# A six-layer linear-attention encoder: a new step order on all engines, values spread by GpSimd, running states by a scan

## The chip, the cores and the metric

The kernel runs on the 8 cores of one Trainium2 chip, each core with one sequence of 1024 tokens and no traffic between them. The metric is the device time in microseconds of the slowest core, as the median of several runs. A core has TensorE (PE in the profile, its weight loads apart as PEld), VectorE (DVE), ScalarE (ACT), GpSimd (POOL) and SyncE (SP, which here only issues DMAs).

## The reference

```python
xn = layernorm(x)                                 # x: (8, 1024, 128), one sequence a core
out = x + encoder(xn) + quantised_linear(xn)
# encoder: 6 layers, 16 heads of 8, 16 features a head, model 128, feed-forward 512
q, k, v = h@Wq+bq, h@Wk+bk, h@Wv+bv               # per head
phi(y) = [exp(u-n), exp(-u-n)] / 4;  u = y@omega / 8**.25, n = |y|**2 / (2*sqrt(8))
num_i = sum_{j<=i} (phi(q_i).phi(k_j)) v_j        # causal linear attention, running key-value states
den_i = sum_{j<=i}  phi(q_i).phi(k_j)
h1 = layernorm(h + (num/(den+1e-6))@Wo + bo)*g1 + be1
h  = layernorm(h1 + relu(h1@W1+bf1)@W2 + bf2)*g2 + be2
```

## The kernel before, in words

A sequence is 4 blocks of 256 tokens (`NB = 4`); a unit is one block in one layer, so there are `U = 24` units. The kernel is a software pipeline of 28 steps (`for g in steps`). In one step, unit `g.f` is projected to queries, keys and values and turned into features, the unit before it (`g.a`) goes through attention, the one before that (`g.b`) through the first norm and the up projection, and the oldest (`g.c`) through the down projection and the second norm; `g.pre` normalises an input block. Every engine has its own instruction list, written out by hand; lists meet only at semaphores (`ck.wait(name, unit, per, k)`), and an engine that waits holds up all that stands behind it in its list.

On PE a step runs: `keys_values(a)` L432 (products of keys and values for 8 subchunks of 32 tokens, into PSUM bank B), `project_out(b)` L471, `feed_down(c, 0)` L502, `scores(a, 0)` L410, `feed_down(c, 1)`, `project(f)` L362, `scores(a, 1)`, `values_in(f)` L394, `logits(f)` L378 (key half, then query half), the transposition of z1(b) L488, `attend_states(a)` L446, two `transpose_keys(f)` L402, `attend(a)` L456, four `hidden(b, k)` L491, the transposition of z2(c) L488. On ACT: squares and copies of the projection L601 and L602, key features L624, h1 of unit b L655, query features L632 and L633, four `hide(b, k)` L638 (relu), x of unit c L676. On DVE: `add_states(a)` (8 additions L728, then the masked spread L733), `add_rest(b)` L762, statistics, `add_hidden(c)` L772, `mask_scores(a)` L712, z1 (L703), `store_values(f)` L783, `rest_of_h1(b)` L874, z2 (L703), two `store_keys(f)` L864, `divide(a)` L743 to L752. On POOL: reciprocal deviations L976 and L978, then hs L1036 and h1 L1040, xs L1048 and x_tok L1052, x_lo L1003.

`keys_values(a)` waits for `att_ready(a-1)`, since `divide` reads bank B, and bank B takes the key-value products next. Three banks G go round in a ring, in the order of the list in L260: each tenant waits for the readers of the tenant three places before it (`freed`). The other products share the score banks X.

Of the kernel before, what the change touches and what calls it, by code (L numbers as in the profile page):

```python
# [45 lines left out]
D1 = D + 1  # L46
FF = 512
# [16 lines left out]
C_OM = C_STATE + 4 * D1  # L64
# [30 lines left out]
SCORE_TENANTS = ("kt0", "kt1", "z1", "h0")  # L95


def build(nc, x, weights_in, vectors, rows, bo_first, be2_last, wq_t, wscale, bias, const, out):
# [3 lines left out]
    with ExitStack() as ctx:  # L102
# [3 lines left out]
        def sem(name):  # L106
# [35 lines left out]
        ktok = sb("ktok", [P, NG, T])  # L142
        vbd = sb("vbd", [P, 2, CH, H, SUB * D1])
        pw = sb("pw", [P, 4, SCORES])
        cum = sb("cum", [P, NB, NH, 4 * D1])
        st = sb("st", [P, NH, NG, 4 * D1])
# [41 lines left out]
            coef_ready bias_summed e_bias_ready e_masked_ready warmed vbd_set cum_set  # L188
            stats0 mv0 vep0 rstd0 z0_ready z0_transposed x0_dim x0_tok
            projected squares_ready copies_ready logits_ready k_features q_features q_masked v_projected v_stored  # L190
            k_transposed ktok_stored scores_ready pw_ready kv_ready state_added state_ready
# [12 lines left out]
        class Clock:  # L204
# [8 lines left out]

            def wait_state(self, u, k):

                if u >= 0:
                    self.eng.wait_ge(s["state_added"], (NB * NH - 1) * (u // NB) + NH * (u % NB) + k)

        def state_adds(u):
            return NH - (u % NB == NB - 1)  # L220

        class Step:
# [15 lines left out]
            def quant(self, k):  # L238
# [11 lines left out]
                 "ff": [("t2_ready", 1, 1)], "v": [("v_stored", SUB, SUB)],  # L250
                 "h1": [("relu_ready", 4, 2)], "h2": [("relu_ready", 4, 3)], "h3": [("relu_ready", 4, 4)],
# [5 lines left out]
        for g in steps:  # L257
            warm_start = g.i if g.i == -2 else None
            warm_ff, warm_hidden = (g.i if n else None for n in WARM_FILL.get(g.i, (0, 0)))
            for what, u in (("warm_start", warm_start), ("wo", g.b if g.b != U - 1 else None), ("ff", g.c), ("qk", g.f), ("warm_ff", warm_ff), ("v", g.f),  # L260
                            ("l0", g.f), ("l1", g.f), ("eT", g.quant(2)), ("wo", g.a if g.closing else None),
                            ("h1", g.b), ("h2", g.b), ("h3", g.b),
                            ("warm_hidden", warm_hidden), ("e", g.quant(2)), ("x0", g.pre), ("warm_x0", warm_start)):
# [54 lines left out]
        def _(pe):  # L318
# [59 lines left out]
            def logits(f):  # L378

                to = [bank("l0", f), bank("l1", f)]  # L380
                ck.wait("squares_ready", f, 1, 1)
                ck.wait("copies_ready", f, 1, 1)
                pe.wait_ge(s["coef_ready"], 2 * (f // NB + 1))
                half = [slice(0, HALF), slice(HALF, P)]
                for j in (1, 0):
                    for g in range(NG):
                        mm(to[g][:, j * T:(j + 1) * T], coef[half[g], f // NB, j, :], lin[half[g], j, :], start=True, stop=False,  # L387
                           tile_position=(HALF * g, 0), skip_group_check=True)
                    for g in range(NG):
                        last = mm(to[g][:, j * T:(j + 1) * T], cst[half[g], C_NEG:C_NEG + P], sq[half[g], j, :], start=False, stop=True,  # L390
                                  tile_position=(HALF * g, 0), skip_group_check=True)
                last.then_inc(s["logits_ready"], 1)
# [9 lines left out]
            def transpose_keys(f, g):  # L402

                ck.wait("k_features", f, 2, g + 1)
                to = score_bank(("kt0", "kt1")[g], f, f - 1)
                for n in range(CH):
# [125 lines left out]
            for g in steps:  # L532
                e = g.quant(2)
                if g.a is not None:
                    keys_values(g.a)
# [612 lines left out]
```

## Time and profile before

| | |
|---|---|
| median of 3 runs | 368.58 us (367.37 to 368.94) |
| the profiled execution's own time | 370.3 us |
| its span (slowest core, 7) | 368.5 us; the cores 363.3 to 368.5 us |
| busy share of the span | PE 89%, PEld 73%, DVE 81%, ACT 50%, POOL 43% |
| chain of work that ended last | PE 60%, DVE 17%, "issue" 12%, ACT 8% |
| granted TensorE clock | 0.977 of full speed; 1.00 from 40 to 340 us |

Reading it: a timeline row gives start, duration, engine, line, operation and count. Matmuls overlap their neighbours by a few hundredths of a microsecond, so the length of a PE phase is taken from its start to the start of the next phase. "issue" is time in which an engine waited for nothing that the profile shows. The first `keys_values` starts at 20.54 us, the last at 340.53 us; steps between 52.62 and 327.61 us hold all four units.

### The profile page before, as it was taken

How to read it: one execution, taken by the hardware profiler on the slowest of the kernel's cores; microseconds unless marked ns; L12 is line 12 of the kernel's file. 1: busy time of each engine (PE TensorE's matmuls, PEld its weight loads, DVE VectorE, ACT ScalarE, POOL GpSimd, SP SyncE). 2: the span in 40 equal slices, each digit the busy share in tenths (PEclk: the TensorE clock that was granted, in tenths of full speed). 3: DMA queues.
4: the chain of work that ended last, by engine and by line, in shares of the span. 5: the costliest groups of instructions: out<-in, count | busy, mean ns of one | idle time of the engine just before them, and what ended most of it. 6: DMA issues, size and time to landing. Idle time of an engine off the chain costs nothing.

```text
span 368.5 us, 19831 instructions; the slowest of 8 cores (363.3 to 368.5 us)
## 1 busy us (share of the span) xinstructions
PE 328.1 (89%) x8554; PEld 270.7 (73%) x8554; DVE 296.7 (81%) x1004; ACT 185.4 (50%) x450; POOL 158.8 (43%) x261
## 2 busy tenths in 40 slices
PE   3957889999999989999999989999998999999794
PEld 1734768778877868878878878877887877777673
DVE  3453778998888898888888997889899888788756
ACT  2241365475475375475375376376366366266031
POOL 5250234466254363344564255365245455243213
PEclk9896999999999999999999999999999999999879
DMA  7997000000000000000000000000000000000001
GB/s 150 272 282 237 5 4 4 4 4 4 4 4 2 4 5 4 4 4 4 4 4 4 4 4 4 4 4 4 4 5 4 4 4 2 4 4 4 18 3 43
DMA packets 5862, 10.43 MB, mean 28 GB/s; under 512 B 656, under 2 KB 4112, under 8 KB 5776
## 3 DMA queue, kind: packets, MB, share of 16 engines
q1 hardware_dynamic: 5776, 9.17, 9.2%
q8 instruction: 68, 1.11, 1.2%
q14 instruction: 18, 0.15, 0.1%
HBM read 8.64 MB, written 0.52 MB: 25 GB/s over the span
## 4 chain that ended last, share of the span: by engine, by line
PE 60%; DVE 17%; issue 12%; ACT 8%; DMA 1%; POOL 1%; DVEq 0%; SPq 0%; POOLq 0%; ACTq 0%
PE G L508 11%; PE X L427 9%; PE G L387 7%; PE G L390 5%; PE B L442 4%; PE G L398 4%; PE G L478 4%; DVE z L703 3%; DVE ktok L864 3%; PE G L339 3%; PE G L356 2%; ACT h_hi L655 2%; ACT h_dim L655 2%; ACT feat L624 2%; PE G L357 2%
## 5 line engine op out<-in xcount | busy, mean ns | idle before, releaser
L976 POOL TENSOR_TENSOR vep<-mv,cst 128x2 f32<-128x2 f32 x52 | 10.7, 205 | 123.6 <-DVE mv L698 121.4
L601 ACT ACTIVATE sq<-G 128x512 f32<-128x512 f32 x24 | 14.3, 597 | 83.8 <-PE G L360 83.8
L624 ACT ACTIVATE feat<-G,e_bias 128x256 f32<-128x256 f32 x48 | 20.2, 471 | 67.9 <-PE G L390 67.9
L508 PE MATMUL G<-w,relu 128*128 128x128 f32 x384 | 53.0, 281 | 0.0
L427 PE MATMUL X<-qm,feat 32*32 32x64 f32 x3072 | 42.6, 226 | 8.8 <-issue 8.6
L508 PEld LDWEIGHTS G<-w,relu 128*128 128x128 f32 x384 | 46.5, 191 | 3.2 <-issue 1.0
L712 DVE TENSOR_TENSOR pw<-X,cst 128x512 f32<-128x512 f32 x48 | 30.9, 686 | 20.1 <-PE X L427 20.0
L728 DVE TENSOR_TENSOR cum<-cum,B 128x36 f32<-128x36 f32 x186 | 35.6, 191 | 11.3 <-PE B L442 5.5
L427 PEld LDWEIGHTS X<-qm,feat 32*32 32x32 f32 x3072 | 31.8, 103 | 16.9 <-issue 8.9
L783 DVE TENSOR_TENSOR vbd<-G,r 32x256 f32<-32x256 f32 x96 | 39.9, 415 | 3.6 <-PE G L398 1.3
L632 ACT ACTIVATE qm<-G,e_masked 128x256 f32<-128x256 f32 x96 | 41.5, 504 | 0.0
L1003 POOL TENSOR_TENSOR x_lo<-x_dim,x_hi 128x256 fp32r<-128x256 f32 x23 | 16.7, 727 | 50.1 <-ACT x_dim L676 30.3
L978 POOL TENSOR_TENSOR rstd<-vep,cst 128x2 f32<-128x2 f32 x52 | 36.2, 696 | 4.1
L387 PE MATMUL G<-lin,coef 64*128 64x256 f32 x192 | 32.9, 414 | 0.0
L638 ACT ACTIVATE relu<-G,vec 128x256 f32<-128x256 f32 x72 | 30.2, 534 | 0.7 <-PE G L360 0.7
L703 DVE TENSOR_SCALAR z<-t,mv,rstd 128x128 f32<-128x128 f32 x88 | 29.5, 377 | 1.1 <-POOL rstd L978 1.1
L390 PE MATMUL G<-sq,cst 64*128 64x256 f32 x192 | 30.1, 382 | 0.0
L466 PE MATMUL B<-vbd,pw 128*32 128x36 f32 x1536 | 20.4, 203 | 8.1 <-issue 7.2
L466 PEld LDWEIGHTS B<-vbd,pw 128*32 128x32 f32 x1536 | 16.7, 111 | 12.9 <-issue 12.0
L356 PE MATMUL G<-h_hi,up_hi 128*128 128x256 f32 x72 | 21.6, 300 | 4.9 <-ACT feat L633 3.0
L633 ACT ACTIVATE feat<-G,e_bias 128x256 f32<-128x256 f32 x48 | 24.8, 516 | 0.0
L694 DVE BATCH_NORM_STATS2 stats<-t 128x6 f32<-128x128 f32 x96 | 23.2, 284 | 0.9
(105 smaller groups left out, 788.4 us busy)
## 6 DMA issues: line engine op xcount, KB each, us to landing
w<-in_weights SPq DMA_DIRECT2D x6, 576.0 KB, 15.2
r<-in_rows SPq DMA_DIRECT2D x6, 448.0 KB, 13.7
w<-in_weights SPq DMA_DIRECT2D x6, 192.0 KB, 12.0
xin<-in_x SPq DMA_DIRECT2D x4, 128.0 KB, 6.5
result<-x_tok SPq DMA_DIRECT2D x4, 128.0 KB, 1.8
cst<-const_table SPq DMA_DIRECT2D x1, 293.0 KB, 4.5
vec<-in_vectors SPq DMA_DIRECT2D x1, 66.0 KB, 4.2
bo<-in_bo_first SPq DMA_DIRECT2D x1, 64.0 KB, 4.8
```

Of the source, the lines that this page charges most:

```text
L387: mm(to[g][:, j * T:(j + 1) * T], coef[half[g], f // NB, j, :], lin[half[g], j, :], start=True, stop=False, tile_position=(HALF * g, 0), s ...
L390: last = mm(to[g][:, j * T:(j + 1) * T], cst[half[g], C_NEG:C_NEG + P], sq[half[g], j, :], start=False, stop=True, tile_position=(HALF * g ...
L427: last = mm(X[HC * c:HC * (c + 1), row, at:at + 2 * HC].rearrange("p (v t) -> p v t", v=2), feat[row32, a % 2, 1, g, tok], qm[row32, g, :, ...
L466: last = mm(to[:, :, i, :], pw[:, row, at:at + HC], vbd[:, a % 2, n, head, :].rearrange("p (c k) -> p c k", c=SUB), start=False, stop=(i = ...
L508: last = mm(to[:, n * P:(n + 1) * P], relu[:, k, n * P:(n + 1) * P], weights(c, W_2 + k * P), start=(k == 0 and n == 0), stop=(k == FB - 1 ...
L632: act.activation(qm[:, g, e, :], src, ACT.Exp, bias=e_masked[:, e, f // NB, g:g + 1]).then_inc(s["q_masked"], 1)
L638: act.activation(relu[:, k, :], bank_of[("h0", "h1", "h2", "h3")[k], b][:, 0:T], ACT.Relu, bias=vec[:, b // NB, V_BF1 + k:V_BF1 + k + 1]). ...
L703: last = v.tensor_scalar(dst[:, n * P:(n + 1) * P], src[:, n * P:(n + 1) * P], mv[:, i, n, 0:1], rstd[:, i, n:n + 1], ALU.subtract, ALU.mult)
L712: v.tensor_tensor(pw[:, row:row + 2, :].rearrange("p r (a t) -> p r a t", t=HC), X[:, row:row + 2, 0:SCORES].rearrange("p r (a t) -> p r a ...
L728: v.tensor_tensor(dst.rearrange("p (k e) -> p k e", e=D1), cum[:, a % NB, c, :].rearrange("p (k e) -> p k e", e=D1), term, ALU.add).then_i ...
L783: v.tensor_tensor(vbd[part, f % 2, :, :, c * D1:c * D1 + D], bank_of["v", f][part, 0:T].rearrange("p (n h k) -> p n h k", n=CH, h=H), r[pa ...
L978: g_.tensor_tensor(rstd[:, i, :], vep[:, i, :], pow4, ALU.pow).then_inc(s[signal], 1)
```

## The change

The arithmetic stays the same; where and when it is done changes.

- **PE.** A step now runs: `scores(a, 0)`, `project(f)`, `scores(a, 1)`, `feed_down(c, 0)`, key half of `logits(f)`, `feed_down(c, 1)`, z1 transposition, query half of the logits, `attend_states(a)`, `values_in(f)`, `attend(a)`, `hidden(b, 0)`, `transpose_keys(f)` (one for all), `hidden(b, 1)`, z2 transposition, `hidden(b, 2)`, `hidden(b, 3)`, `project_out(a)`, `keys_values(f)`. The last two stood at the head of the next step. In the closing step (a = 23) both attention parts stand before `feed_down`, and `project_out(23)` after the hidden products.
- **ACT.** `hide(c, 2)` and `hide(c, 3)` come first in the next step; then squares and copies, h1, query features of group 0, key features, query features of group 1, `hide(b, 0)`, x of unit c, `hide(b, 1)`.
- **DVE.** `add_rest(b)`, `add_states(a)`, statistics, `mask_scores(a)`, z1, `spread_states(a)`, `add_hidden(c)` and its statistics, `rest_of_h1(b)`, `store_values(f)`, z2, `divide(a)`, `store_keys(f)`. The 8 additions become one small copy of the carried state and one scan over 324 elements; the key-value products are written to PSUM with a step of 9 elements so that the scan finds each running sum in a row, and the spread states are stored with the subchunk innermost, so that `attend_states` reads with a step of 8 elements. `store_values` is one addition on 128 partitions instead of four on 32; `store_keys` one copy of 512 elements instead of two of 256.
- **POOL.** hs comes right after the first reciprocal deviation. New is `spread_values(f)` after the second: four copies of 256 elements on 32 partitions each, SBUF to SBUF, which waits for `v_biased`. Then xs, x_lo, x_tok, h1.
- **Banks.** Second hidden product moves from the ring to a score bank; ring order and `freed` follow the new PE order.

```diff
-SCORE_TENANTS = ("kt0", "kt1", "z1", "h0")
+SCORE_TENANTS = ("kt", "h1", "z1", "h0")
...
+        vtok = sb("vtok", [P, CH, H * D])
...
-        cum = sb("cum", [P, NB, NH, 4 * D1])
-        st = sb("st", [P, NH, NG, 4 * D1])
+        cum = sb("cum", [P, 2, SEQ])
+        keep = sb("keep", [P, SEQ])
+        st = sb("st", [P, 2, NG * 2 * D1, NH])
...
+            for what, u in (("warm_start", warm_start), ("qk", g.f), ("ff", g.c), ("l0", g.f), ("l1", g.f),
+                            ("warm_ff", warm_ff), ("v", g.f), ("eT", g.quant(2)), ("h2", g.b), ("h3", g.b),
+                            ("warm_hidden", warm_hidden), ("e", g.quant(2)), ("x0", g.pre), ("warm_x0", warm_start),
+                            ("wo", g.a)):
...
             def keys_values(a):
...
+                slots = B[:, 0:SEQ].rearrange("p (g v e s) -> p g v e s", g=NG, v=2, e=D1)
...
-                            last = mm(B[32 * t:32 * t + 32, at:at + 2 * SUB * D1], ktok[:, g, n * P + 32 * t:n * P + 32 * t + 32],
-                                      vbd[:, a % 2, n, head:head + 2, :], start=True, stop=True, tile_position=(0, 32 * t))
+                            to = slots[32 * t:32 * t + 32, g, :, :, 1 + n * SUB:1 + (n + 1) * SUB].rearrange("p v e c -> p v c e")
+                            last = mm(to, ktok[:, g, n * P + 32 * t:n * P + 32 * t + 32],
+                                      vbd[:, a % 2, n, head:head + 2, :].rearrange("p v (c e) -> p v c e", c=SUB),
+                                      start=True, stop=True, tile_position=(0, 32 * t))
...
-                           st[half, c, g, :], start=(c == 0), stop=False, tile_position=(HALF * (t % 2), 32 * t), skip_group_check=True)
+                           st[half, :, g * 2 * D1:(g + 1) * 2 * D1, c], start=(c == 0), stop=False, tile_position=(HALF * (t % 2), 32 * t), skip_group_check=True)
...
             def add_states(a):
 
                 ck.wait("kv_ready", a, 1, 1)
+                first = B[:, 0:SEQ].rearrange("p (k s) -> p k s", s=SLOTS)[:, :, 0]
+                if a % NB == 0:
+                    v.memset(first, 0.0).then_inc(s["carry_placed"], 1)
+                else:
+                    v.tensor_copy(first, cum[:, (a - 1) % 2, :].rearrange("p (k s) -> p k s", s=SLOTS)[:, :, NH])\
+                        .then_inc(s["carry_placed"], 1)
+                ck.wait("carry_placed", a, 1, 1)
...
-                for c in range(state_adds(a)):
...
-                    v.tensor_tensor(dst.rearrange("p (k e) -> p k e", e=D1), cum[:, a % NB, c, :].rearrange("p (k e) -> p k e", e=D1),
-                                    term, ALU.add).then_inc(s["state_added"], 1)
...
+                v.tensor_tensor_scan(cum[:, a % 2, :], keep[:, :], B[:, 0:SEQ], 0.0, ALU.mult, ALU.add)\
+                    .then_inc(s["state_summed"], 1)
+
+            def spread_states(a):
...
+                v.tensor_tensor(st[:, :, :, :],
+                                cum[:, a % 2, :].rearrange("p (k s) -> p k s", s=SLOTS)[:, :, 0:NH].unsqueeze(1)
+                                .to_broadcast([P, 2, 4 * D1, NH]),
+                                cst[:, C_STATE:C_STATE + 8 * D1].rearrange("p (t k) -> p t k", t=2).unsqueeze(3)
+                                .to_broadcast([P, 2, 4 * D1, NH]), ALU.mult).then_inc(s["state_ready"], 1)
...
             def store_values(f):
 
                 ck.wait("v_projected", f, 1, 1)
...
-                for c in range(SUB):
-                    part = slice(HC * c, HC * (c + 1))
-                    v.tensor_tensor(vbd[part, f % 2, :, :, c * D1:c * D1 + D],
-                                    bank_of["v", f][part, 0:T].rearrange("p (n h k) -> p n h k", n=CH, h=H),
...
+                v.tensor_tensor(vtok[:, :, :], bank_of["v", f][:, 0:T].rearrange("p (n d) -> p n d", n=CH),
+                                r[:, f // NB, R_BV, :].unsqueeze(1).to_broadcast([P, CH, P]), ALU.add).then_inc(s["v_biased"], 1)
...
-                v.tensor_copy(ktok[:, g, :], bank_of[("kt0", "kt1")[g], f][:, 0:T]).then_inc(s["ktok_stored"], 1)
+                v.tensor_copy(ktok[:, :, :].rearrange("p g t -> p (g t)"), bank_of["kt", f]).then_inc(s["ktok_stored"], 1)
...
+            def spread_values(f):
+
+                ck.wait("v_biased", f, 1, 1)
+                ck.wait("attended", f - 2, 1, 1)
+                for c in range(SUB):
+                    part = slice(HC * c, HC * (c + 1))
+                    if c:
+                        ck.wait("v_stored", f, SUB, c)
+                    g_.tensor_copy(vbd[part, f % 2, :, :, c * D1:c * D1 + D].rearrange("p n h k -> p (n h) k"),
+                       vtok[part, :, :].rearrange("p n (h k) -> p (n h) k", k=D)).then_inc(s["v_stored"], 1)
+                ck.wait("v_stored", f, SUB, SUB)
```

## Rows read from the trace of the kernel before

**Rows 1.** Busy time by stretch: microseconds, busy (instructions) of each engine, clock, DMA.
```profile
52.62:327.61 274.99, 258.71 (x7097) 217.43 (x7097) 240.40 (x802) 153.69 (x375) 130.27 (x209) 1.00 0.02 4
...
190.14:203.56 13.42, 12.90 (x354) 10.80 (x355) 11.71 (x39) 7.92 (x20) 6.63 (x10) 1.00 0.02 4
```

**Rows 2.** Waits of PE over the span: total us, times, longest.
```profile
PE B L442 <- DVE a_tok L748: 4.8, 14, 0.6
PE G L356 <- ACT feat L633: 3.0, 7, 0.6
```

**Rows 3.** Timeline of PE, one step and the next step's first row.
```profile
203.56 0.71 PE L442 MATMUL B<-vbd,ktok 128*32 128x72 f32 x32 [0.32 <-DVE a_tok L748]
204.20 0.71 PE L478 MATMUL G<-w,a_dim 128*128 128x128 f32 x4
204.75 1.06 PE L508 MATMUL G<-w,relu 128*128 128x128 f32 x8
...
207.43 0.37 PE L356 MATMUL G<-x_hi,heads_hi 128*128 128x256 f32 x1
...
208.33 0.85 PE L427 MATMUL X<-qm,feat 32*32 32x64 f32 x64
209.11 0.71 PE L398 MATMUL G<-w,x_dim 128*128 128x128 f32 x4
209.78 0.70 PE L387 MATMUL G<-lin,coef 64*128 64x256 f32 x4
...
211.71 0.44 PE L488 MATMUL X<-cst,z 128*128 128x128 f32 x2
212.07 0.76 PE L453 MATMUL B<-st,feat 64*32 64x36 f32 x64
212.77 0.66 PE L407 MATMUL X<-cst,feat 128*128 128x128 f32 x4
213.35 0.67 PE L466 MATMUL B<-vbd,pw 128*32 128x36 f32 x53
214.70 0.32 PE L466 MATMUL B<-vbd,pw 128*32 128x36 f32 x11 [0.67 <-issue]
214.95 0.39 PE L356 MATMUL X<-h_hi,up_hi 128*128 128x256 f32 x1
...
216.83 0.71 PE L442 MATMUL B<-vbd,ktok 128*32 128x72 f32 x32
```

**Rows 4.** Groups by line on DVE: busy us, mean ns of one, idle before.
```profile
L783 DVE TENSOR_TENSOR vbd<-G,r 32x256 f32<-32x256 f32 x96 | 39.9, 415 | 3.6 <-PE G L398 1.3
L728 DVE TENSOR_TENSOR cum<-cum,B 128x36 f32<-128x36 f32 x186 | 35.6, 191 | 11.3 <-PE B L442 5.5
L712 DVE TENSOR_TENSOR pw<-X,cst 128x512 f32<-128x512 f32 x48 | 30.9, 686 | 20.1 <-PE X L427 20.0
...
L694 DVE BATCH_NORM_STATS2 stats<-t 128x6 f32<-128x128 f32 x96 | 23.2, 284 | 0.9
...
L864 DVE COPY ktok<-X 128x256 f32<-128x256 f32 x48 | 18.2, 420 | 2.2 <-PE X L407 1.5
```

**Rows 5.** Timeline of ACT in one step, key features to first relu.
```profile
198.38 0.84 ACT L624 ACTIVATE feat<-G,e_bias 128x256 f32<-128x256 f32 x2 [2.29 <-PE G L390]
...
202.16 0.54 ACT L638 ACTIVATE relu<-X,vec 128x256 f32<-128x256 f32 x1
```

**Rows 6.** Timeline of DVE, first and last operation of one `divide`.
```profile
202.39 0.18 DVE L743 TENSOR_SCALAR rden<-B 128x32 f32<-128x32 f32 x1
...
203.45 0.45 DVE L752 STREAM_TRANSPOSE a_dim<-a_tok 128x256 f32<-128x256 f32 x1
```

**Rows 7.** Groups by line on POOL.
```profile
L978 POOL TENSOR_TENSOR rstd<-vep,cst 128x2 f32<-128x2 f32 x52 | 36.2, 696 | 4.1
...
L1036 POOL TENSOR_TENSOR hs<-z,r 128x256 f32<-128x256 f32 x24 | 17.6, 732 | 1.2 <-DVE z L703 1.2
```

**Rows 8.** z1 and z2 on DVE, 190 to 245 us: ns min/median/max.
```profile
L703 DVE TENSOR_SCALAR z<-t,mv,rstd x16: 333/338/751, 197.1 to 242.6; 128x128 f32<-128x128 f32 x16
```

More of the change, by code:

```diff
@@ L534, in _ @@
                 if g.a is not None:
-                    keys_values(g.a)
-                if g.b is not None and g.b < U - 1:
-                    project_out(g.b)
-                if g.c is not None:
-                    feed_down(g.c, 0)
-                if g.a is not None:
                     scores(g.a, 0)
-                if g.c is not None and g.b != U - 1:
-                    feed_down(g.c, 1)
                 if g.f is not None:
@@ L574, in _ @@
                 if g.b is not None:
-                    for k in range(FB):
-                        hidden(g.b, k)
+                    hidden(g.b, 0)
+                if g.f is not None:
+                    transpose_keys(g.f)
+                if g.b is not None:
+                    hidden(g.b, 1)
+                if g.more:
+                    transpose_z("z2", g.c, z2, "z2_ready", "z2_transposed")
+                if g.b is not None:
+                    hidden(g.b, 2)
+                    hidden(g.b, 3)
                 keep_warm("warm_hidden", g.i, WARM_FILL.get(g.i, (0, 0))[1])
@@ L585, in _ @@
                         keep_warm("warm_x0", g.i, 1)
+                if g.a is not None:
+                    project_out(g.a)
+                if g.f is not None:
+                    keys_values(g.f)
         @block.scalar
@@ L667, in _ @@
                     ck.wait("ff_down", g.b - 1, 1, 1)
-                    for k in range(FB):
-                        hide(g.b, k)
+                    hide(g.b, 0)
                 if g.more:
@@ L909, in _ @@
                     normalise_input(g.pre)
-                if g.c is not None and g.a is not None:
-                    add_hidden(g.c)
                 if g.a is not None:
@@ L921, in _ @@
                         rest_of_h1(g.b)
+                if g.a is not None:
+                    spread_states(g.a)
+                if g.closing:
+                    divide(g.a)
                 if g.c is not None:
-                    if g.a is None:
-                        add_hidden(g.c)
+                    add_hidden(g.c)
                     ck.wait("t2_ready", g.c, 1, 1)
                     norm_stats(t2, 2, lambda: ck.wait("stats2", g.c, CH, CH), "stats2", "mv2")
+                if g.b is not None and g.b < U - 1:
+                    rest_of_h1(g.b)
                 if g.f is not None:
@@ L930, in _ @@
                     normalise_input(g.pre)
-                if g.closing:
-                    divide(g.a)
-                if g.b is not None and g.b < U - 1:
-                    rest_of_h1(g.b)
                 if g.more:
```

181 lines of the change are left out of this document (85 added, 96 removed).

## Prediction

> **What bounds the kernel now.** I read the busy time by stretch first. Over the 20 full steps PE is busy 258.71 of 274.99 us, DVE 240.40, ACT 153.69, POOL 130.27, at full clock [rows 1]. So PE is nearly, but not quite, the bound: a step lasts 274.99/20 = 13.75 us. The waits of PE say where it stands still: 14 times at `keys_values` for the product of `divide`, 7 times at a hidden product for the last query feature [rows 2].
>
> The timeline of PE gives the rest. The step from 203.56 us lasts 13.27 us. In it `attend` takes 214.95-213.35 = 1.60 us instead of some 0.70 (its twin `attend_states`, with as many records, takes 0.70), because the engine lacked instructions ("issue"). Without that gap the step is 13.27-0.90 = 12.37 us, and nothing in it waits for data [rows 3]. The step before it has no such gap and lasts 13.42 us [rows 1]; so 1.05 us of an ordinary step are waits for data, and a step with a gap hides them behind it. Over 20 steps: 274.99-20*12.37 = 27.6 us lost. I read some 10 gaps of this kind on the same timeline, together about 9 us; the quantised branch adds 0.32 us of PE work in 4 steps, 1.3 us; the remaining 17 us are waits for data. That is what the change can win in these steps.
>
> The cause of the waits is the order. After the logits ACT does key features, h1, query features: 202.16-198.38 = 3.78 us [rows 5], and the last hidden product's bank waits for the last of them. DVE then still has z2, two key copies and `divide` ahead of `keys_values`.
>
> **The new step on PE.** Phase lengths from start to start [rows 3]: one half of the scores 0.78, `project` 0.90, both halves of `feed_down` 207.43-204.75-0.78 = 1.90, a transposition 0.36, logits 1.93, values 0.67, states 0.70, key transposition 0.58, `attend` 0.70, hidden 216.83-214.95-0.36 = 1.52, `project_out` 0.55, `keys_values` 0.64. With t = 0 at `scores(a, 0)` and no waits the new order gives: scores and projection to 2.46, `feed_down` 0 to 3.41, key logits to 4.38, `feed_down` 1 to 5.33, z1 to 5.69, query logits to 6.65, states to 7.35, values to 8.02, `attend` to 8.72, first hidden to 9.10, key transposition to 9.68, second to 10.06, z2 to 10.42, third and fourth to 11.18, `project_out` to 11.73, `keys_values` to 12.37. Now each input against its due time. For a hand-over I add 0.15 us: `a_tok` was done before 203.45, `keys_values` began at 203.56 [rows 3, 6].
>
> **ACT.** h1 can start at 5.8, while PE does the query logits, and ends by 6.75 (two of the ten operations that take 3.78 us). The other eight start at 6.8 and take about 2.9 [rows 5]. The first five are done at 8.6, the key transposition wants them at 9.10; all are done at 9.7, the fourth hidden product wants them at 10.80. Both waits of rows 2 that came through ACT are gone, with 0.4 and 1.0 us in hand. The two relus moved into the next step (about 0.4 us each, by pace of the same operations) are due at 0.78 (the bank of `project`) and 3.4; they are covered by the scores, except where a weight split stands ahead of them, some 0.3 us in 5 steps: 1.5 us in all.
>
> **DVE, head of the step.** Gone: 8 additions at 191 ns [rows 4], 1.5 us. New: a copy of 36 elements, about 0.2 as one such addition, and the scan of 324 elements. At the pace of L712 (686 ns for 512 elements [rows 4]) the scan takes 0.43; the other end is what it replaces, 1.5. I take the middle, 1.0. Between `kv_ready` (0.15) and the masking of the scores, which can't start before 2.6, stand copy, scan and statistics (two of 284 ns and their sums, some 0.7): the scan may take 1.5 us and costs nothing. The price of a slower one would be its excess over that in each step. Masking (1.2) and z1 (0.6) end at 4.4, due 5.2; the spread of the states fills the time until `add_hidden` at 5.5.
>
> The Trainium skill, "DVE: opcode table, instruction layouts, handler registers and perf-mode slots", section 6, has the scan at half throughput, since its feedback costs a bubble an element. By that it would take twice the elementwise 0.35 or so, an estimate of 0.7 to 0.8 us; it still lies inside the gap.
>
> **DVE and POOL, tail of the step.** Four additions of 415 ns become one [rows 4]: -1.25 us. Two key copies of 420 become one of 512 elements, near 0.69: -0.1. Values are in PSUM at 8.02, so `v_biased` comes at 8.6. DVE goes on with z2: two halves of 338 ns, but one half took 751 [rows 8]. I read the long ones as meeting a POOL operation on SBUF, and now four copies of `spread_values` start at that moment: z2 ends at 9.2 or, with one such collision, 9.6. `divide` takes 203.90-202.39 = 1.51 [rows 6]: done at 10.7 to 11.1, due 11.03. `store_keys` ends at 11.35 to 11.75, due 11.58. So the tail costs 0 to 0.2 us; I take 0.1 a step.
>
> `spread_values` is the unseen cost. The nearest row is hs, 732 ns for 256 elements with two inputs [rows 7]. Half of it, 0.37, is the low end for one input. The high end is double, 1.46, if 32 short rows of 8 elements cost as much again; POOL can be that much dearer than the size says, as the power of 2 elements takes 696 [rows 7]. I take 0.5, between the low end and hs, as nearest in kind. With 0.08 for each one's own wait the four end at 8.7+4*0.58 = 11.0; due 11.58. It is hidden up to 0.64 each. Behind it POOL has xs, x_lo (due in `project` of the next step at 13.4), x_tok and h1, four operations of 0.73 and their handshakes: ending at 14.3, that is 1.9 us into the next step, where the reciprocal deviation is due to be asked for at about 2. That fits narrowly; late by a little it eats the 0.8 us in hand at z1.
>
> **The ends.** The first 40 us wait on loads and instructions (both as before); the moved `keys_values` changes nothing there that I can price, 0 to +0.6. In the closing step PE waits for the states before `feed_down`, but a later `project_out` still comes about when it did: 0, between -1.5 and +1.5.
>
> **Sum.** New step: 12.37, gaps 9/20 = 0.45, quantised 0.07, splits 0.07, tail 0.1: 13.06 against 13.75, -0.69 in 20 steps = -13.8. The two full-size steps outside lose only 0.2 to 0.5 to waits: -0.4. Together about -14 against the profiled execution's own 370.3 us, 356. That execution lies 1.7 us above the median of 368.58, so I forecast 354.5 us. Own range 349 (no tail cost, fewer gaps) to 361.
>
> **Rivals.**
> *Strided streams on PE (slower).* `keys_values` now writes each element 9 elements from the last, `attend_states` reads with a step of 8. All streams of before are in runs. The logits' 16 records of 256 columns, two side by side, give 1.93/(8*256) = 0.94 ns a column; at that pace four side by side would need 32*72/4*0.94 = 0.54 of the 0.64 us of `keys_values` and 64*36/4*0.94 = 0.54 of the 0.70 of `attend_states` [rows 3]. So there is little slack: at half pace both take 1.08, +0.82 a step, times 24 is +20, and against -14 the time is 374; at a third of the pace 400. It decides from a slowing of 1.85. For it: PE is the bound. Against: no row shows any effect of a step. Chance 0.12 for slower, 0.05 for a mild slowing that leaves 361 to 366.
> The Trainium skill, "SBUF — State Buffer", section "Door 1: The DMA port swizzle", says that non-contiguous PSUM patterns slow matmuls significantly and that SBUF steps beyond 16 bytes pay at each new line. It names this rival; no row of before bears it out.
> *GpSimd too slow.* From 0.64 us a copy `keys_values` waits; at 0.73 by 0.3 us a step, partly instead of the gaps (361); at 1.0 by 1.4, no gain left (369); at 1.2 by 2.2, 385. Chances 0.07 faster, 0.04 same, 0.06 slower.
> *The gain goes elsewhere.* PE runs closer to its instruction supply, the gaps grow or POOL's long list delays z1: within 0.5% 0.04, slower 0.04.
> *Forecast* 0.58.
>
> So faster 0.58+0.05+0.07 = 0.70, same 0.08, slower 0.22; 0.5% is what a measurement here can tell from no change. The range takes in the forecast, the mild cases, no gain, and half pace: 349 to 374.
>
> **What would show it.** Right: period of `keys_values` 12.4 to 12.6 in steps without a gap, no wait of PE for L633 or `a_tok` above 0.2, `keys_values` still 0.64 and `attend_states` 0.70, four POOL copies of 0.4 to 0.6, a scan below 1.5, DVE busy some 2 us less a step. Wrong: PE waiting at `keys_values` for POOL, those two phases longer, or z1 late behind POOL's reciprocal deviation.

## Result: slower by 2.2%, and the profile after

The changed kernel takes 378.38 us (median of 4 runs, 375.83 to 383.09) against 368.76 (367.37 to 369.54) for the kernel before, run beside it: a ratio of 1.0225, interval 1.0185 to 1.0265. The forecast was 354.5 us, with 349 to 374 as its range. The time is slower, and outside the range. The medians are of all runs, while the ratios leave out runs in which half of the chip was slowed or that lie over 1.5% above the kernel's fastest: one of four here and, below, six of ten of e1_st_runs, two of four of e3_closing, two of five of e4_all and one of ten of e12_gaps_only.

Spans first. The cores now take 367.6 to 375.9 us, where they took 363.3 to 368.5: every core is slower, and they lie 8 us apart. The profiled core is the slowest, core 6. In this view of it, a line is a stretch: its length, then the busy time of PE, PEld, DVE, ACT and POOL, the granted clock, DMA. The stretches are steps, from one `keys_values` to the next, but for the middle one, which is a part of the second step.

```profile
79.30:96.94 17.64, 15.19 (x360) 12.62 (x359) 10.34 (x32) 9.58 (x23) 11.55 (x19) 0.90 0.01 3
178.16:194.03 15.87, 14.76 (x356) 12.33 (x355) 9.27 (x30) 7.74 (x19) 9.34 (x16) 0.89 0.01 3
182.44:185.50 3.06, 3.06 (x14) 2.65 (x15) 2.47 (x5) 0.00 (x0) 1.25 (x2) 0.55 0.00 0
194.03:206.93 12.90, 12.90 (x355) 10.99 (x354) 9.22 (x29) 8.24 (x20) 8.97 (x14) 1.00 0.02 4
304.56:320.24 15.68, 15.68 (x356) 13.07 (x355) 8.92 (x28) 6.67 (x16) 7.05 (x12) 0.78 0.01 2
```

The fourth line is the step as it was meant to be: PE busy from end to end, at full clock, 12.90 us against 13.42 in [rows 1]. The new order did take the waits out. But the forecast asked for 12.4 to 12.6. The three other steps are much longer. They are busy too; what they lack is clock: between 182.44 and 185.50 it is 0.55, so nearly all of this stretch is at the lower level of 1.2 GHz (0.50), and 14 matmuls take 3.06 us. The 20 full steps of core 6 take 281.1 us; those of the eight cores lie between 272.2 and 281.1, with a median of 274.6 (before: 273.4 to 275.0, median 274.1; worked out from the starts of `keys_values`, as all such sums below).

The waits of PE (total, times, longest), where [rows 2] were:

```profile
PE X L427 <- issue: 14.2, 13, 4.5
PE G L480 <- ACT relu L641: 6.7, 5, 1.6
...
PE B L455 <- DVE st L745: 2.6, 1, 2.6
```

Both waits of [rows 2] have gone: no line for `a_tok`, none for a query feature. Three others stand here. `scores` (L427) lacks instructions (4.5 of its 14.2 us fall in the first steps and 2.2 in the closing one); `project_out` (L480) waits for a relu in five steps; `attend_states` (L455) waits for the spread states once, in the closing step.

Now the phases. This is the timeline of PE in the clean step, cut to the first row of some phases, to be read against [rows 3]:

```profile
194.03 0.71 PE L443 MATMUL B<-vbd,ktok 128*32 128x72 f32 x32
194.66 0.85 PE L427 MATMUL X<-qm,feat 32*32 32x64 f32 x64
...
201.66 1.28 PE L455 MATMUL B<-st,feat 64*32 64x36 f32 x64
202.87 0.71 PE L397 MATMUL G<-w,x_dim 128*128 128x128 f32 x4
203.51 0.77 PE L468 MATMUL B<-vbd,pw 128*32 128x36 f32 x64
204.21 0.39 PE L352 MATMUL X<-h_hi,up_hi 128*128 128x256 f32 x1
```

`keys_values` with its stepped output takes 194.66-194.03 = 0.63 us; it took 0.64. `attend_states` with its stepped input takes 202.87-201.66 = 1.21 us; it took 0.70. That is 0.51 of the 0.53 us by which 12.90 stands above the forecast's 12.37. The other phases pass small amounts between them. The groups by line (busy us, mean ns of one, idle before) show the same in their means; before, L453 had 198 ns where L455 has 243.

```profile
L455 PE MATMUL B<-st,feat 64*32 64x36 f32 x1536 | 30.4, 243 | 2.6 <-DVE st L745 2.6
L443 PE MATMUL B<-vbd,ktok 128*32 128x72 f32 x768 | 17.0, 229 | 0.0
L1020 POOL COPY vbd<-vtok 32x256 f32<-32x256 f32 x96 | 40.8, 425 | 37.6 <-DVE vtok L793 33.2
L1048 POOL TENSOR_TENSOR hs<-z,r 128x256 f32<-128x256 f32 x24 | 27.8, 1158 | 37.6 <-DVE z L712 37.6
L738 DVE TENSOR_TENSOR_SCAN cum<-keep,B 128x324 f32<-128x324 f32 x24 | 19.9, 828 | 0.8
L793 DVE TENSOR_TENSOR vtok<-G,r 128x256 f32<-128x256 f32 x24 | 10.2, 425 | 39.1 <-PE G L397 39.1
L745 DVE TENSOR_TENSOR st<-cum,cst 128x576 f32<-128x576 f32 x24 | 18.0, 751 | 0.0
L872 DVE COPY ktok<-X 128x512 f32<-128x512 f32 x24 | 15.8, 657 | 0.4 <-PE X L407 0.3
```

Scan and copies stand about as they were priced: 828 ns for the scan (1.0 taken; the estimate beside it was 0.7 to 0.8), 425 for a copy of values on GpSimd (0.5 taken), 657 for the key copy (0.69 taken). One operation that the forecast left out of this is longer: hs on GpSimd takes 1158 ns, where it took 732 [rows 7]. In an ordinary step it now starts 0.16 us after DVE's spread of the states (751 ns) and runs beside it. In the kernel before the two never met. Nothing on PE waited for it.

Last, the timeline of PE at the places of the new waits: the ring wait at 96.33, a gap in the scores at 182.44, and the closing step from 347.59.

```profile
96.33 0.68 PE L480 MATMUL G<-w,a_dim 128*128 128x128 f32 x4 [1.09 <-ACT relu L641]
...
180.49 0.84 PE L427 MATMUL X<-qm,feat 32*32 32x64 f32 x62
182.44 0.27 PE L427 MATMUL X<-qm,feat 32*32 32x64 f32 x2 [1.11 <-issue]
182.64 2.01 PE L510 MATMUL G<-w,relu 128*128 128x128 f32 x8
...
303.95 0.68 PE L480 MATMUL G<-w,a_dim 128*128 128x128 f32 x4 [1.61 <-ACT relu L641]
...
347.59 1.49 PE L427 MATMUL X<-qm,feat 32*32 32x64 f32 x127
351.26 0.21 PE L427 MATMUL X<-qm,feat 32*32 32x64 f32 x1 [2.18 <-issue]
354.10 1.28 PE L455 MATMUL B<-st,feat 64*32 64x36 f32 x64 [2.63 <-DVE st L745]
```

- *The ring.* In the four quantised steps, and in one early step that normalises an input block, further products stand in the ring of three banks: x0 in the early one, eT and e in the quantised ones. The tenant three places before `project_out`'s is then h2 and no longer v, and PE, at the end of the step, waits for the relu that reads h2. In the four quantised steps that is 1.09, 1.39, 1.09 and 1.61 us.
- *The gaps.* All gaps ("issue") of one core between 50 and 345 us sum to 5.3 to 7.9 us before and 5.4 to 8.1 after: the same sum, elsewhere. They now fall mostly in the second half of the scores. From `keys_values` to there, PE gets 32+64+6+64 matmuls in about 3 us, each with its own weight load.
- *The clock.* It fell behind the gap of 1.11 us, behind the wait of 1.61 and behind a gap of 1.36 in the first step shown (it ends at 83.72). It did not fall behind each of them: behind the ring's waits of 1.09, 1.39 and 1.09 us the next steps of this core took 13.5 to 13.9 us. A fall on core 6 costs about 1.9 to 2.8 us (15.68-12.90 = 2.78 for the last). I count one wherever a core's step is over 1.4 us longer than the shortest of the eight cores in that step. So counted core 6 has three, cores 1, 5 and 7 one each. Core 2 has a smaller one that the count leaves out: behind its ring wait of 1.40 us the clock is 0.50 from 164.17 to 167.58, and the step takes 14.21 us. In the full steps of the kernel before the clock never fell.
- *The closing step.* From the last `keys_values` to the last `project_out` it takes 14.2 to 15.2 us by core, where it took 9.9 to 12.9. From that `keys_values` to the end of the span, medians over the cores, it is 29.3 against 25.2.

### The profile page after: what moved, and what is told of

It is laid out like the page before. It is cut to its first block, busy times and chain, and to the rows that moved or that the text cites. A ratio compares the mean times of both kernels' runs of the same rounds, so it can differ in the third digit from the quotient of the medians.

```text
span 375.9 us, 19646 instructions; the slowest of 8 cores (367.6 to 375.9 us)
## 1 busy us (share of the span) xinstructions
PE 336.9 (90%) x8554; PEld 279.6 (74%) x8554; DVE 246.7 (66%) x771; ACT 191.8 (51%) x450; POOL 210.9 (56%) x357
## 3 DMA queue, kind: packets, MB, share of 16 engines
q8 instruction: 68, 1.11, 1.3%
## 4 chain that ended last, share of the span: by engine, by line
PE 87%; issue 6%; DVE 3%; ACT 2%; DMA 1%; POOL 1%; POOLq 0%; DVEq 0%; ACTq 0%
PE G L510 14%; PE X L427 11%; PE G L385 9%; PE B L455 8%; PE G L388 6%; PE B L468 5%; PE G L352 4%; PE B L443 4%; PE G L397 4%; PE G L480 3%; PE X L407 3%; PE G L356 3%; PE G L353 3%; PE X L490 3%; PE X L352 2%
## 5 line engine op out<-in xcount | busy, mean ns | idle before, releaser
L660 ACT ACTIVATE h_hi<-X,vec 128x256 fp32r<-128x256 f32 x24 | 13.5, 564 | 98.9 <-PE X L490 98.9
L1020 POOL COPY vbd<-vtok 32x256 f32<-32x256 f32 x96 | 40.8, 425 | 37.6 <-DVE vtok L793 33.2
L427 PE MATMUL X<-qm,feat 32*32 32x64 f32 x3072 | 43.8, 228 | 14.2 <-issue 14.2
L983 POOL TENSOR_TENSOR vep<-mv,cst 128x2 f32<-128x2 f32 x52 | 15.5, 298 | 65.6 <-DVE mv L707 65.4
L1048 POOL TENSOR_TENSOR hs<-z,r 128x256 f32<-128x256 f32 x24 | 27.8, 1158 | 37.6 <-DVE z L712 37.6
L427 PEld LDWEIGHTS X<-qm,feat 32*32 32x32 f32 x3072 | 32.7, 104 | 21.1 <-issue 14.8
L635 ACT ACTIVATE qm<-G,e_masked 128x256 f32<-128x256 f32 x96 | 40.9, 489 | 14.5 <-PE G L388 13.4
L793 DVE TENSOR_TENSOR vtok<-G,r 128x256 f32<-128x256 f32 x24 | 10.2, 425 | 39.1 <-PE G L397 39.1
L455 PEld LDWEIGHTS B<-st,feat 64*32 64x32 f32 x1536 | 26.1, 124 | 13.1 <-issue 7.9
L455 PE MATMUL B<-st,feat 64*32 64x36 f32 x1536 | 30.4, 243 | 2.6 <-DVE st L745 2.6
L712 DVE TENSOR_SCALAR z<-t,mv,rstd 128x128 f32<-128x128 f32 x88 | 27.8, 358 | 1.1 <-POOL rstd L985 1.1
L641 ACT ACTIVATE relu<-X,vec 128x256 f32<-128x256 f32 x48 | 22.6, 475 | 4.7 <-PE X L356 3.0
L636 ACT ACTIVATE feat<-G,e_bias 128x256 f32<-128x256 f32 x48 | 23.8, 497 | 0.0
L388 PEld LDWEIGHTS G<-sq,cst 64*128 64x128 f32 x192 | 20.5, 206 | 3.0
```

The costliest lines, as they stand in the source:

```text
L427: last = mm(X[HC * c:HC * (c + 1), row, at:at + 2 * HC].rearrange("p (v t) -> p v t", v=2), feat[row32, a % 2, 1, g, tok], qm[row32, g, :, ...
L455: mm(B[32 * t:32 * t + 32, c * 4 * D1:(c + 1) * 4 * D1].rearrange("p (t k) -> p t k", t=2), feat[half, a % 2, 0, g, HC * c:HC * (c + 1)], ...
L635: act.activation(qm[:, g, e, :], src, ACT.Exp, bias=e_masked[:, e, f // NB, g:g + 1]).then_inc(s["q_masked"], 1)
L636: act.activation(feat[:, f % 2, 0, g, :], src, ACT.Exp, bias=e_bias[:, f // NB, g:g + 1]).then_inc(s["q_features"], 1)
L712: last = v.tensor_scalar(dst[:, n * P:(n + 1) * P], src[:, n * P:(n + 1) * P], mv[:, i, n, 0:1], rstd[:, i, n:n + 1], ALU.subtract, ALU.mult)
L1020: g_.tensor_copy(vbd[part, f % 2, :, :, c * D1:c * D1 + D].rearrange("p n h k -> p (n h) k"), vtok[part, :, :].rearrange("p n (h k) -> p ( ...
```

## The experiments

Each kernel was timed beside the kernel before. Its median in the three sets was 368.75 (set 1: e1 to e4), 369.89 (set 2: e7 to e10) and 370.87 us (set 3: e5, e6, e11, e12). Each edit is on the changed kernel unless another is named.

### Set 1: each suspected cost taken away by itself, then all

**e1_st_runs** stores the states so that `attend_states` reads them in runs; DVE's spread writes with steps instead.

```diff
-        st = sb("st", [P, 2, NG * 2 * D1, NH])
+        st = sb("st", [P, NH, 2, NG * 2 * D1])
...
-  st[half, :, g * 2 * D1:(g + 1) * 2 * D1, c], start=(c == 0), ...
+  st[half, c, :, g * 2 * D1:(g + 1) * 2 * D1], start=(c == 0), ...
...
-                v.tensor_tensor(st[:, :, :, :],
+                v.tensor_tensor(st[:, :, :, :].rearrange("p c t k -> p t k c"),
```

> The changed kernel with one edit: the spread states are stored with the 36 columns of a subchunk in a run, as before, and VectorE writes them with a step instead; attend_states reads runs. Theory A (TensorE pays for the step of 8 elements in its moving operand): attend_states goes from 1.19 back to 0.70 us, an ordinary step from 12.90 to 12.41, the whole by 24 times 0.49 = -11.8 us, near 366.5. Theory B (the phase is long for another reason: its new neighbours, or the products it adds to in bank B now having been written with a step): it stays at 1.19 and the time near 378. VectorE's spread (751 ns) may grow if its own stepped write costs; it has over 1 us in hand.

Measured: 373.34 us (367.81 to 380.72, 10 runs), ratio 1.001 (0.9967 to 1.0052). The groups by line (the last is GpSimd's hs):

```profile
L745 DVE TENSOR_TENSOR st<-cum,cst 128x576 f32<-128x576 f32 x24 | 28.9, 1202 | 0.0
L455 PE MATMUL B<-st,feat 64*32 64x36 f32 x1536 | 18.8, 198 | 3.1 <-DVE st L745 3.1
L1048 POOL TENSOR_TENSOR hs<-z,r 128x256 f32<-128x256 f32 x24 | 35.0, 1460 | 36.9 <-DVE z L712 36.9
```

A record of `attend_states` is back at 198 ns, the clean step at 12.39 us: the stepped read is the cause, in full. DVE pays 451 ns a step for its stepped write and delays nothing on PE in an ordinary step; hs, which runs beside that write, grows by another 302 ns. The time fell by 5 us by the medians and by 8 by the ratios, not by 12. The median core's 20 steps went from 274.6 to 267.3; there were nine clock falls where there had been six, and the gaps of a core sum to 7.2 to 9.8 us.

**e2_quant_bank** takes eT and e out of the ring. They use free halves of other banks: the values' bank, and the score bank of the first hidden product; the waits that this needs are added.

```diff
-  ("warm_ff", warm_ff), ("v", g.f), ("eT", g.quant(2)), ("h2", g.b), ("h3", g.b),
-  ("warm_hidden", warm_hidden), ("e", g.quant(2)), ("x0", g.pre), ...
+  ("warm_ff", warm_ff), ("v", g.f), ("h2", g.b), ("h3", g.b),
+  ("warm_hidden", warm_hidden), ("x0", g.pre), ...
...
+                bank_of["eT", e] = bank_of["v", g.f][:, T:2 * T]
+                bank_of["e", e] = bank_of["h0", g.b][:, T:2 * T]
```

> The changed kernel with one edit: the two products of the quantised branch leave the ring of three banks (one takes the free half of the values' bank, the other of the first hidden product's score bank), so that project_out again follows the values in its bank and not the third hidden product. Theory A (the four long steps wait for a relu through the ring): the waits of 1.1 to 1.6 us at project_out in four steps go, these steps fall from 14.5 to 15.5 us to about 13.3; -5 us, and -2 us more where the wait let the clock fall: near 372. Theory B (the quantised work itself is long, or VectorE is): the steps stay above 14.5.

Measured: 371.31 us (369.03 to 373.64), ratio 1.0074 (1.004 to 1.0109). The quantised steps take 13.3 to 14.6 us (one 16.5, with a fall) where they took 14.5 to 16.1 (one 17.6), and the median core's 20 steps 267.7. The ring is worth about 7 us, more than its 5.2 us of waits, as the falls behind them also went (four left, of six).

**e3_closing** does both `feed_down` phases before the attention parts in the closing step, to cover the wait for the states.

```diff
                 if g.closing:
+                    feed_down(g.c, 0); feed_down(g.c, 1)
                     attend_states(g.a)
                     attend(g.a)
```

(The diff is shown shortened: the same calls are left out further down.)

> The changed kernel with one edit: in the closing step both feed_down parts stand again before the attention parts, so TensorE has 2 us of work while it waits for the states. Theory A (the end got longer by this order): the wait of 2.6 us at attend_states falls below 1 us and the time by 2 us, near 376.5. Theory B (the end is long through the missing instructions and a late project_out): no change beyond 0.5 us.

Measured: 378.98 us (373.64 to 393.36, 4 runs; no ratio). From the last `keys_values` to the end of the span the median core takes 27.9 us instead of 29.3, and the wait of 2.63 us is gone on five cores and 0.6 to 0.7 on three. That is 1.4 us, and the spread of the slowest core's time hides it; the time by itself shows nothing.

**e4_all** is the three together.

> All three edits together. If the three costs are separate they add: -11.8, -6, -2 from 378.4 gives 358.5 us, faster than the kernel before by 10 us, which is what the new order is worth by itself. If removing one only uncovers another wait (the tail on VectorE and GpSimd, or the instruction supply), ordinary steps stay above 12.6 us and the time above 362.

Measured: 362.92 us (358.98 to 386.45, 5 runs), ratio 0.9794 (0.9725 to 0.9863): faster than before. The clean step is 12.40 us, against the 12.37 that the forecast read out of [rows 3]. The 20 full steps take 257.5 to 263.5 us, with a median of 260.8. That is 13.3 less than the 274.1 before, so in these steps the new order is worth what the forecast gave it, 13.8, once the two costs are off its back. What is left is the falls, eight of them, the gaps (6.8 to 9.5 us a core), and the end, 27.8 us from the last `keys_values` where it was 25.2. This is the line of PE's waits that has most of the gaps; 4.1 of its 11.5 us fall in the first steps and 2.2 in the closing one:

```profile
PE X L439 <- issue: 11.5, 11, 4.1
```

### Set 2: the stepped read alone, the gaps, GpSimd, the ends

**e7_before_step** is the kernel *before* with only its states stored as the change stores them; two DVE operations write them.

```diff
-        st = sb("st", [P, NH, NG, 4 * D1])
+        st = sb("st", [P, NG, 4 * D1, NH])
...
-                           st[half, c, g, :], start=(c == 0), ...
+                           st[half, g, :, c], start=(c == 0), ...
```

> The kernel before with one edit: the spread states are stored with the subchunk innermost, so that attend_states reads with a step of 8 elements, as in the changed kernel (VectorE writes them in two operations). Theory A (the step itself costs TensorE 0.49 us a step): attend_states rises from 0.70 to 1.19 us here too; in ordinary steps the wait at the last hidden product, 0.71 us, shrinks by as much and hides it, so the time rises by 0 to 3 us, to 369 to 372. Theory B (only the new order made the phase long): it stays at 0.70.

Measured: 370.75 us (368.77 to 373.44), ratio 1.0042 (1.0004 to 1.008). Groups by line, and two lines of PE's waits:

```profile
L453 PE MATMUL B<-st,feat 64*32 64x36 f32 x1536 | 30.4, 243 | 0.0
...
PE B L442 <- DVE a_tok L748: 3.8, 11, 0.6
```

The record costs 243 ns here too, so the layout alone does it, without the new order. But the kernel loses only 1.5 us of the 12 that 24 phases cost: the hidden products, which waited for the last query feature, start later and wait that much less (2.24 us for the phase become 1.74), and the wait for `a_tok` shrinks. The gaps shrink too: a core has 2.4 to 5.8 us of them, where it had 5.3 to 7.9. Why a slower `attend_states` leaves fewer gaps isn't shown; e1_st_runs is the same thing the other way round. A kernel with data waits pays such a cost out of its waits; the changed one has hardly any left to pay from in its ordinary steps.

**e8_ff_between** is e4_all with `feed_down(c, 0)`, 8 matmuls of 1 us in all, moved between `project` and the second half of the scores, to spread the short instructions.

```diff
                     project(g.f)
+                if g.c is not None:
+                    feed_down(g.c, 0)
                 if g.a is not None:
                     scores(g.a, 1)
-                if g.c is not None:
-                    feed_down(g.c, 0)
```

> The kernel with all three edits (362.9 us), and feed_down 0 moved between the projection and the second half of the scores. The changed order puts key-value products, both halves of the scores and the projection in a row, some 330 short instructions in 3.1 us. Theory A (the gaps in which TensorE lacks instructions come where short instructions crowd): the gaps at the second scores shrink from 0.3 to 1.1 us to less than half, the clock falls less often behind them, and the time falls by 3 to 8 us. Theory B (their number and length follow the whole instruction stream, not the local order): they only move to other phases, with the same sum of 7 to 9 us a core, and the time stays within 2 us; masking comes 1 us later, which may cost 0.1 us a step at z1.

Measured: 357.24 us (356.63 to 359.41), ratio 0.9698 (0.9649 to 0.9746), 5.7 us below e4_all, and by the ratios to the kernel before, as the two ran in different sets, 1%. The gaps of a core sum to 1.9 to 4.9 us (e4_all: 6.8 to 9.5), and no full step has a fall. The cores' 20 steps draw together: 255.9 to 258.9.

**e9_dve_values** is e4_all with the values spread by four DVE additions, as before, and no copies on GpSimd.

> The kernel with all three edits (362.9 us), and the values spread by four VectorE additions as in the kernel before, GpSimd's four copies gone. Theory A (moving them off VectorE is what keeps its tail short): VectorE's tail grows by 1.25 us, its divide and key copy end late, ordinary steps go from 12.40 to about 13.2 us and the time to about 375. Theory B (VectorE had that much slack, the order alone did it): ordinary steps stay below 12.6 us and the time near 363.

Measured: 390.11 us (389.44 to 392.41), ratio 1.059 (1.0537 to 1.0642). The clean step is 13.75 us; PE now waits for DVE at three places:

```profile
PE X L502 <- DVE z L727: 8.7, 19, 1.1
PE G L492 <- DVE a_dim L780: 8.3, 18, 1.1
...
PE G L533 <- DVE vbd L811: 4.9, 4, 1.3
```

So the part of the change that the forecast called its unseen cost, GpSimd's copies, carries it: 1.35 us in a clean step, 27 us over 20. More was lost than the 375 us expected: the waits for z and for the product of `divide` come in nearly every step, one on top of the other, and the clock falls in 18 full steps where it fell in eight. Part of the 1.35 isn't owed to the copies alone: this kernel also has e1_st_runs's stepped write, which keeps DVE busy 0.45 us longer a step than the change as it was made.

**e10_ends** is e4_all with x0 out of the ring too, and `project_out(23)` ahead of the hidden products of the closing step.

```diff
+            bank_of["x0", b] = X[:, 3, T:2 * T]
...
+                if g.closing:
+                    project_out(g.a)
                 if g.b is not None:
                     hidden(g.b, 0)
```

> The kernel with all three edits (362.9 us), and two more: the transposed input blocks leave the ring of banks (one wait of 1.5 us at project_out in an early step), and in the closing step project_out stands again before the hidden products. Expected: from the last key-value product to the last project_out 11 us instead of 13.3, the early wait gone, and with the fall of the clock behind it: -3.5 to -5 us, near 358.5. If the last project_out was not what set the end, only the early wait shows, -1.5.

Measured: 357.02 us (354.77 to 358.67), ratio 0.9677 (0.9622 to 0.9732). The early step goes from 13.5 to 11.5 us, and from the last `keys_values` to the last `project_out` it is 10.6 to 12.2 us, inside the 9.9 to 12.9 of the kernel before. The falls are still there: eight in the full steps.

### Set 3: how the read's cost depends on the step, one line moved, and the best

**e5_step2** and **e6_step4** keep the changed kernel, with 2 or 4 subchunks innermost in the states, so that the moving operand of `attend_states` has a step of 2 or 4 elements (8 or 16 bytes) instead of 8; DVE needs four operations or two for it.

```diff
-        st = sb("st", [P, 2, NG * 2 * D1, NH])
+        st = sb("st", [P, NH // 2, 2, NG * 2 * D1, 2])
```

> The changed kernel with the spread states stored with 2 subchunks innermost, so that attend_states reads with a step of 2 elements (8 bytes); VectorE spreads them in four operations. At a step of 1 its 64 records take 0.70 us, at a step of 8 they take 1.19. Theory A (only a step at which each element is alone in its piece of memory costs): 0.70 us here. Theory B (any step costs): 1.19 us. The Trainium skill, SBUF - State Buffer, section Door 1: The DMA port swizzle, has lines of 16 bytes in SBUF that want two hits each to keep the rate; by that a step of 8 bytes would still be free.

> The changed kernel with 4 subchunks innermost: attend_states reads with a step of 4 elements (16 bytes); VectorE spreads in two operations. Theory A (an element alone in its piece costs, and pieces are no longer than 16 bytes): 1.19 us, as at a step of 8. Theory B (cost grows with the step): between 0.70 and 1.19. Theory C (pieces of 32 bytes): 0.70. By the page named for the step of 2, 16 bytes is the first step that pays.

Measured, one run each: 372.83 and 383.1 us. Their groups by line, e5_step2 first:

```profile
L455 PE MATMUL B<-st,feat 64*32 64x36 f32 x1536 | 18.9, 198 | 2.8 <-DVE st L746 2.8
```
```profile
L455 PE MATMUL B<-st,feat 64*32 64x36 f32 x1536 | 30.0, 242 | 2.7 <-DVE st L746 2.7
```

A step of 8 bytes is free: 198 ns, as in runs. At 16 bytes the whole cost is there, 242, and at 32 it is 243. So the cost sets in between 8 and 16 bytes and doesn't grow from there to 32. The Trainium skill, "SBUF — State Buffer", section "Door 1: The DMA port swizzle", says that SBUF has lines of 16 bytes and wants two accesses to each for full bandwidth: with 4-byte elements a step of two gives two to a line, a step of four gives one. Those rows agree. The same sentences also put the step that is still free at four fp32 elements; read so, they differ from the 242 ns at 16 bytes, and the measurement decides. The same place says that any non-contiguous pattern in PSUM slows matmuls significantly; here the measurement differs, 229 ns a record of `keys_values` with a step of 36 bytes and 229 without, and the measurement decides.

**e12_gaps_only** is the changed kernel with nothing but the line of e8_ff_between moved; the stepped read, the ring and the closing wait stay.

> The changed kernel with one edit: feed_down 0 between the projection and the second half of the scores (in the closing step too); stepped states, the ring and all else as in the change. Theory A (crowded short instructions make the gaps, and gaps of about 1 us let the clock fall on single cores, so the slowest core pays most): gaps sum to under 5 us a core instead of 5.4 to 8.1, falls in the full steps become rarer, -5 us or more: near 372. Theory B (it needs the shorter step of the other edits): within 2 us of 378.

Measured: 368.75 us (366.68 to 372.73, 10 runs), ratio 0.9965 (0.9927 to 1.0003). One phase moved gives 9.6 us against the changed kernel's 378.38. Where from: gaps of a core 1.5 to 4.1 us, their median 3.0 instead of 6.8; a clean step of 12.73, 0.17 shorter; and the slowest core's 20 steps are 271.5 instead of 281.1, since no core has three falls. Falls are not gone, though. There are eight, and six stand right behind the last quantised step, as here on core 7, with its timeline and its stretches:

```profile
293.82 0.68 PE L480 MATMUL G<-w,a_dim 128*128 128x128 f32 x4 [1.60 <-ACT relu L641]
...
297.52 0.42 PE L427 MATMUL X<-qm,feat 32*32 32x64 f32 x3 [1.63 <-issue]
```
```profile
294.43:311.36 16.93, 15.30 (x356) 12.95 (x355) 8.92 (x28) 6.67 (x16) 7.02 (x12) 0.80 0.01 3
```

The ring's wait and a gap stand close together there. Without any wait for the ring but with the crowd (e10_ends) there are eight falls in full steps; with the ring's waits and no crowd (e12) eight; with neither (e11) none. e4_all and e8_ff_between still have the early step's wait of 1.51 us: of e4_all's eight falls two stand behind it, and e8_ff_between has none at all. Both kinds of idle time feed the falls.

**e11_best** is e8_ff_between and e10_ends together.

> All edits that gained, together: states in runs, quantised products and input blocks out of the ring, closing order with feed_down before and project_out ahead of the hidden products, and feed_down 0 between the halves of the scores. The order of the scores gave -5.7 us and the ends -5.9 on top of 362.9; if they add, 351.5 us, at most 353.5. If both took the same falls of the clock, 355.

Measured: 353.2 us (352.81 to 355.09), ratio 0.9562 (0.9506 to 0.9617). It beats both kernels; the cores' spans lie within 2.4 us, 348.6 to 351.0, and the 20 full steps take 257.1 to 259.2.

## Why the prediction was wrong

**The steps that held.** The waits for the product of `divide` and for the query feature are gone; nothing on PE in the clean step waits. The tail is as worked out: `divide` ends 11.4 us into the step and the last copy of values at 11.35, which with `attend_states` 0.5 longer ahead of them is the forecast's 10.7 to 11.1 and, nearly, its 11.0. Scan, copies and key copy were sized within 0.2 us and hidden. DVE is busy 246.7 us instead of 296.7, 2.1 us a step less. The output of `keys_values` costs nothing. The gaps kept their sum. e4_all has the step that the forecast computed. The collision that it feared in the tail didn't come: no half of a z takes over 424 ns on core 6, though the copies run beside some of them, where up to 767 stood before.

**The step that failed first: strided streams.** The forecast had the mechanism as a rival, at 0.12 for a loss and 0.05 for a mild one, and took 0 in the sum because no row of before shows a stepped stream. It then priced the rival for both streams, at half pace, as 0.82 us a step. Only the read pays, 0.51 us a step, or 12 us over 24: 243 ns a record instead of 198. That is no small term beside a gain of 14, and an unknown on the engine that bounds the kernel, with no cover at all, should have stood in the sum with more than nothing.

**The step that was missing: the ring.** The forecast's "quantised 0.07" counts PE's extra work and not the tenants. It did not count three places back from `project_out` with e and eT present. With its falls the ring cost 7 us.

**The ends** were taken as 0, within 1.5. On the median core the closing step costs 4.1 us: its `project_out` did not come "about when it did". The core with the longest end before hid most of this from the slowest core's span.

**The gaps** were taken as a sum, 9 us in 20 steps, and the sum held. What was missed is where they fall and what stands behind them: lumped in the scores, and with the ring's waits, they let the clock fall, three times on core 6.

**The sum again**, for core 6 and 20 steps: forecast 274.99-13.8 = 261.2, measured 281.1, so 19.9 to explain. Stepped read 20*0.51 = 10.2; ring waits 5.2; falls about 7 (2.78 for the one behind 304.56, 15.87-12.90-1.11 = 1.86 for the one behind 182.44, and about 2 for the first, as the other cores took 15.5 to 16.1 for the step that took 17.64). That is 22.4. Against it stand allowances that were not used: 2.0 for the tail, and 1.6 of the 9 for the gaps (core 6 has 7.4 us of them in these steps). 18.8 is explained; the rest, about 1 us, isn't assigned. Outside these steps core 6 lost 0.45 us in the step before the closing one and 0.95 from its last `keys_values` to the end of the span, against core 7 before.

**One rival was mis-summed.** "GpSimd too slow" gives 369 us for copies of 1.0 us and 385 for 1.2. But a wait of 1.4 us in each of 20 steps is 28 us and puts the time near 383, and 2.2 us puts it near 399. This changes nothing here, since a copy took 0.43 us.

**What stays open.** Which idle stretch lets the clock fall and which does not: on core 6 waits of 1.09 (twice) and 1.39 us had no fall behind them, a gap of 1.11 had one; in the kernel before core 4 has a gap of 1.29 us that ends at 131.99, and its clock stays at 1.00 over the next 10 us. So the length of one idle stretch by itself doesn't decide it. Why hs is longer beside the spread isn't shown either, only that it grows with it (1158 ns beside 751, 1460 beside 1202). Why PE lacks instructions where it does is read only from the place and from e8 and e12, where 1 us of long matmuls among the short ones halved the gaps; no run changed the number of short instructions alone.

## What to carry to other kernels

Before a change of layout for the benefit of one engine, list who else reads the buffer and with what step, and price that read where that engine is the bound: moving the step from PE's read to DVE's write (e1_st_runs) cost DVE 0.45 us a step that it had to spare and gave PE 0.51 that it had not. Look also at what runs beside it on the engines that share the work: hs on GpSimd grew by 0.3 us with it. When an order is rewritten, walk each shared ring in its rare steps too, with all their tenants, and not only in the ordinary one. When waits are taken out of the engine that sets the time, what is left of idle time matters more, and so does how it is lumped: mix short instructions with long ones.

## What the runs showed of the hardware

- The moving operand of a 64x36 matmul, in fp32 from SBUF: 198 ns a record with steps of 4 and 8 bytes, 242 at 16, 243 at 32. An output step of 36 bytes in PSUM: 229 ns with and without.
- DVE, one multiplication of 576 elements: 751 ns written in runs, 1202 with a step of 288 bytes in its output.
- GpSimd's hs (256 elements, two inputs): 732 ns in the kernel before, 1158 where it runs beside DVE's multiplication of 751 ns, 1460 beside the same at 1202 ns.
- A scan of 324 elements from PSUM takes 828 ns, where an elementwise operation of 512 elements takes 683.
- A GpSimd copy of 256 elements on 32 partitions in rows of 8: 425 ns; hs of [rows 7], on 128 partitions and with two inputs, took 732. What the short rows add no run separates.
- Some 166 short matmuls in 3 us, each with its own weight load, end in gaps of 0.2 to 1.4 us on every core; behind such a gap or a wait a core may be granted half the clock for the next 3 to 7 us (0.55 from 182.44 to 185.50, 0.78 over the step from 304.56), and its neighbours not.
